# Ranking 200,000 edges: block-major one-hots made by VectorE from broadcast block numbers instead of by TensorE and ScalarE, and gate scaling moved from VectorE to ScalarE

## The chip, the cores and the metric

The kernel runs on one core of a Trainium2 chip. The metric is the device time of one execution in microseconds (us). The engines are TensorE (PE, with its weight loads shown apart as PEld), VectorE (DVE), ScalarE (ACT), GpSimd (POOL) and SyncE (SP, which here only issues DMAs). Each runs its own instructions in program order and waits for the others by semaphores.

## The reference, cut to what matters

Four graph layers are applied one after the other to 6,250 nodes of 48 features over 200,000 edges: a gated convolution followed by four attention layers, two plain convolutions, a second gated convolution, and a normalised convolution. What the change touches is the part of the two gated convolutions that depends on the edge alone, and the sorting of the edges that all layers share:

```python
src, dst = edge_index[0], edge_index[1]
gate = silu(edge_attr @ F1W + F1b) @ F2W + F2b            # [E, 40] -> [E, 48] -> [E, 48]
cw   = where(distances < CUT, 0.5 * (cos(pi * distances / CUT) + 1.0), 0.0)
msg  = (gate + logit) * h[dst] * (cw * mult[dst])[:, None]
agg  = segment_sum(msg, src, num_segments=N)
```

The kernel computes `gate * cw` once for both gated layers, beside each other (96 columns), and writes it, with the edge's attributes, keys and cutoff weight, as one record of 139 floats to the edge's place in a sorted order.

## The kernel before, in words

Nodes are cut into 49 blocks of 128. An edge belongs to a cell (block of its source, block of its destination), and edges are stored sorted by cell, in chunks of 8. The program has these stages: a start that counts the edges of every cell and fills the 148 MB record array with padding by DMA; a ranking loop that gives each edge its slot, computes its gates and scatters its record; a stage that builds one-hot matrices; and then the layers, each a spread loop and a gather-and-sum loop. The change lies in the ranking loop and in the start.

**The ranking loop.** `walk(nc, engine, NQ, steps)` writes on each engine a software pipeline of NQ = 391 turns; a turn treats 4 columns of 128 edges (CQ = 4). A step `(lag, f)` in turn k calls `f(k - lag)`, and the order of the list is the order of the engine's instructions in the turn. No scheduler reorders them. The lists are

```python
walk(nc, act, NQ, [(1, counts), (1, mlp2), (0, fill), (0, turned), (0, mlp1)])                     # L830
walk(nc, pe, NQ, [(1, mlp_1), (2, mlp_2), (0, turn), (1, row), (1, update), (0, mlp_t), (1, look)]) # L1129
walk(nc, dve, NQ, [(1, count_parts), (0, hots), (0, ea_parts), (2, gates), (1, place)])             # L1543
```

For the gates: SyncE loads the attributes (`load_ea`, L563); VectorE splits them in three bf16 parts (`ea_parts`, L1501 and L1503); TensorE turns them (`mlp_t`, L1107); ScalarE copies the turned attributes out of PSUM (`mlp1`, L819); TensorE multiplies by the first weights (`mlp_1`, L1115, three matmuls of 512 columns); ScalarE applies Silu (`mlp2`, L825); TensorE multiplies by the second weights in float32 (`mlp_2`, L1124); and VectorE multiplies the result in PSUM by the cutoff weight `w_e` and puts it into the record (`gates`, L1540 and L1541). `mlp_1(k)` waits for the copy `mlp1(k)` (semaphore `eate`), `mlp_2(k)` for the Silu and for the gates of two turns earlier (`kept`).

For the slots: VectorE makes one-hot rows of the two block numbers of each edge, edge-major (`hots`, L1410: 128 edges on the partitions, 98 columns). TensorE transposes them (`turn`, L1074) and ScalarE copies the transposes out of PSUM (`turned`, L801), which gives the block-major one-hots `sdt` (98 partitions, 4 x 128 edges). TensorE multiplies these with themselves (`row`, L1082) and with the running counts (`look`, L1091 and L1093), and adds the edges to the counts (`update`, L1100). ScalarE copies the counts (`counts`, L807), VectorE splits them (`count_parts`, L1509 and L1511) and finds the slots (`place`, L1517 to L1531).

ScalarE also fills the rest of the record (`fill`, L811 to L813). GpSimd scatters the four records of a turn by indirect DMA (`scatter`, L699) once slots, gates and fill are there.

**The start.** VectorE makes one-hots for counting, TensorE counts (98 rounds, until 196 us). Meanwhile ScalarE's and SyncE's queues issue 13 padding DMAs each (L782, L552), 5,560 KB apiece; SyncE's begin after its parameter loads. The first attribute load stands behind SyncE's 13.

Of the kernel before, what the change touches and what calls it, by code (L numbers as in the profile page):

```python
# [6 lines left out]
BF16 = mybir.dt.bfloat16  # L7
# [8 lines left out]
P = 128  # L16
# [125 lines left out]
def build(nc, a, out):  # L142
    ctx = ExitStack()
    with ctx:
# [201 lines left out]
        def halves(t, n):  # L346
# [23 lines left out]
        iota_used = sem("iota_used")  # L370
        pads_stored = sem("pads_stored")
        sd_made, sd_counted = sem("sd_made"), sem("sd_counted")
        off = {n: sem("off_" + n) for n in ("starts", "base", "ast")}
# [4 lines left out]
        q = {n: sem("rank_" + n) for n in (  # L378
            "sd", "t", "te", "mcp", "mx", "row", "look", "upd", "prod", "base", "eq", "rank", "slot",
            "ea", "eat", "eate", "hid", "act", "g", "kept", "filled")}  # L380
# [122 lines left out]
        def _(sp):  # L503
# [53 lines left out]
            stg4 = stg.rearrange("p (u j c) -> p u j c", u=U, c=RW)  # L557

            def load_ea(k, s):
                hold(sp, "sp", (q["filled"], 3 * k - 9), (q["eat"], k - 3))  # L560
                for rows, n, edges_of in edge_halves(a["edge_attr_40"]):
                    w = min(CQ, n - k * CQ) if isinstance(k, int) else CQ
                    sp.dma_start(ea_p4[rows, s, 0:w, 0, :],  # L563
                                 edges_of.rearrange("(p t) c -> p t c", t=n)[:, bass.ds(k * CQ, w), :]).then_inc(ea_staged[s], 16)

            walk(nc, sp, NQ, [(0, load_ea)])

# [211 lines left out]
        def _(act):  # L779
            act.wait_ge(cleared, 1)  # L780
            for c in range(NS // 20):
                act.dma_start(rec_flat[c * 20 + 10:c * 20 + 20].rearrange("s p c -> p s c"),  # L782
                              pad.unsqueeze(1).to_broadcast([P, 10, C8 * RW])).then_inc(pads_stored, 16)
# [6 lines left out]
            stg4 = stg.rearrange("p (u j c) -> p u j c", u=U, c=RW)  # L790
            sdt2 = sdt.rearrange("p (u c) -> p u c", u=2)
# [17 lines left out]
            def fill(k, s):  # L809
                hold(act, "act", (scattered[s], (k - s) * (16 * CQ // U)), (ea_staged[s], (k - s) * (32 // U) + 32))  # L810
# [10 lines left out]
            def mlp2(k, s):  # L821
# [206 lines left out]
        def _(pe):  # L1028
# [12 lines left out]
            pe.matmul(psv[0:NB, 3, 0:CQ * NB], ident[0:NB, 0:NB], m0[0:NB, :], start=True, stop=False, skip_group_check=True)  # L1041
            count(0, 0)
            count(1, 1)
            with pe.Fori(1, NCC // 2) as i:
                for u in range(2):
# [12 lines left out]
                      skip_group_check=True).then_inc(off["base"], 1)  # L1058
            pe.wait_ge(params_loaded, PARAMS * 16)
            for l in range(L):  # L1060
                last = pe.matmul(psv[0:H, 6, l * H:(l + 1) * H], wm_t[0:H, l * H:(l + 1) * H], wub[0:H, l * H:(l + 1) * H],
                                 start=True, stop=True)
# [4 lines left out]
            hid2 = hid.rearrange("p (u t c) -> p u t c", u=2, c=P)  # L1067

            def turn(k, s):
                r = s % 2  # L1070
                pe.wait_ge(q["sd"], k + 1)
                wait(pe, q["te"], k)
# [24 lines left out]
            def update(k, s):  # L1097
                pe.wait_ge(q["mcp"], k + 1)
# [257 lines left out]
        def _(dve):  # L1356
# [19 lines left out]
            do(dve.tensor_copy(iop[:, :], ioi[:, 1000:1001]))  # L1376
            dve.sem_inc(iota_used, 1)
            dve.wait_ge(consts_ready, 5)
            do(dve.tensor_copy(identb[:, :], ident[:, :]))
# [113 lines left out]
            def hots(k, s):  # L1493
                wait(dve, q["upd"], k - 3)
                wait(dve, q["prod"], k - 3)
                one_hots(sd4v[0:P, s], bass.ds(k * CQ, CQ), CQ).then_inc(q["sd"], 1)

            def ea_parts(k, s):

                hold(dve, "dve", (ea_staged[s], (k - s) * (32 // U) + 32))  # L1500
# [31 lines left out]

            def gates(k, s):
                r = s % 2
                dve.wait_ge(q["g"], k + 1)
                wait(dve, scattered[s], (k - s) * (16 * CQ // U))
                gv = stg4[0:P, s]
                o = psv[0:P, 6 + r, 0:CQ * W96].rearrange("p (t c) -> p t c", c=W96)
                cut = w_e[0:P, bass.ds(k * CQ, CQ)].unsqueeze(2).to_broadcast([P, CQ, H])
# [515 lines left out]
```

## Time and profile before

| what | value |
|---|---|
| median of 3 runs | 14422.83 us (14420.73 to 14424.56) |
| the profiled execution's own time | 14439.23 us |
| its span, first to last instruction | 14436.2 us |
| start, until the first attributes land | 0 to 402 us |
| ranking loop | 402 to about 2790 us |
| busy share of the whole span | PE 83%, DVE 84%, ACT 56%, POOL 46% |

The table sets the median beside one profiled execution. The span is what the rows below are taken from; durations in it are of that one execution. A busy share over the whole span is a mean over stages with different limits, so the ranking loop is read from its own window. In rows of the trace, "arena" is the one large buffer in which nearly all tiles lie, and "ps" is PSUM.

### The profile page before, as it was taken

To read this page: it belongs to the slowest core of one execution; us is meant where nothing else is said; L and a number is where in the kernel's file an instruction comes from. 1 tells how busy PE (TensorE), PEld (TensorE's weight loads), DVE (VectorE), ACT (ScalarE), POOL (GpSimd) and SP (SyncE) were. 2 spreads that over 40 slices of the span, in tenths; PEclk is the share of its full clock that TensorE was granted. 3 is DMA by queue.
4 is the path that set the end of the run, shared out by engine and by line. 5 is a ranking of instruction groups with operands and counts; after the bars stand their busy time and mean duration, and the time that the engine had idled before them with its cause. 6 is when DMAs were issued, how large, how long until landed. Compare 5 with 4: busy or idle time off the path is not lost.

```text
span 14436.2 us, 629801 instructions
## 1 busy us (share of the span) xinstructions
PE 12006.1 (83%) x196113; PEld 10166.6 (70%) x196114; DVE 12152.6 (84%) x30027; ACT 8150.1 (56%) x25978; POOL 6611.7 (46%) x7657
## 2 busy tenths in 40 slices
PE   2899999976776899979997999989996767587666
PEld 2666666765665878878887888878886666576656
DVE  5788888767888989988998899888997789688897
ACT  0344444245666688857886788868884212067630
POOL 0566666634443544435442544344441355564336
PEclk9999999998855955576555855585555578685587
DMA  9322222475898788848884888768887966589957
GB/s 380 96 60 60 60 60 60 50 163 200 282 312 248 292 224 224 224 182 268 224 224 141 309 224 223 192 243 243 227 226 229 321 201 222 137 307 312 283 186 204
DMA packets 3472104, 3003.68 MB, mean 208 GB/s; under 512 B 2332483, under 2 KB 2809876, under 8 KB 3471750
## 3 DMA queue, kind: packets, MB, share of 16 engines
q1 hardware_dynamic: 2746678, 1318.56, 34.0%
q0 software_dynamic: 236192, 860.68, 20.6%
q10 hardware_dynamic: 489008, 821.78, 15.3%
q8 instruction: 100, 1.64, 0.0%
q14 instruction: 126, 1.03, 0.0%
HBM read 1855.14 MB, written 1144.89 MB: 208 GB/s over the span
## 4 chain that ended last, share of the span: by engine, by line
PE 37%; DMA 18%; DVE 15%; issue 10%; SPq 9%; ACT 7%; DVEq 2%; ACTq 1%; POOL 1%; POOLq 0%
DMA chunk_layer_rows<-arena 7%; PE ps L1264 6%; PE ps L1124 5%; PE ps L1298 5%; PE ps L1115 5%; PE ps L1284 4%; DVE arena L1849 4%; SPq L617 3%; DMA arena<-edge_hot_b 3%; DMA chunk_rows<-arena 3%; ACT arena L985 2%; PE ps L1232 2%; PE ps L1107 2%; ACT arena L819 2%; DMA chunk_gated<-arena 2%
## 5 line engine op out<-in xcount | busy, mean ns | idle before, releaser
L1232 PE MATMUL ps<-block_tables,arena 128*128 128x98 bf16 (+2 forms) x56160 | 2480.1, 202 | 638.5 <-DVE arena L1762 330.7
L1264 PE MATMUL ps<-arena 128*128 128x49 bf16 x56160 | 2585.4, 213 | 499.2 <-DVE arena L1792 260.3
L1264 PEld LDWEIGHTS ps<-arena 128*128 128x128 fp8e4 x56160 | 2324.5, 115 | 798.2 <-issue 780.9
L1232 PEld LDWEIGHTS ps<-block_tables,arena 128*128 128x128 bf16 x56160 | 2251.0, 100 | 868.0 <-ACT arena L923 337.0
L737 POOL COPY block_tables<-arena 128x294 bf16 (+2 forms) x2340 | 1429.2, 611 | 2337.8 <-PE ps L1232 1359.0
L923 ACT ACTIVATE arena<-ps 128x392 f32<-128x392 f32 (+1 forms) x3900 | 1711.4, 480 | 1126.8 <-PE ps L1232 582.9
L699 POOL DMA_INDIRECT edge_records<-arena x1563 | 1554.6, 995 | 1233.2 <-DVE arena L1541 841.6
L985 ACT ACTIVATE arena<-arena,small 128x49 f32<-128x49 f32 x8320 | 1997.3, 323 | 100.4
L721 POOL DMA_INDIRECT arena<-chunk_layer_rows,map_a x1040 | 997.4, 959 | 1780.7 <-ACT arena L985 1689.2
L1762 DVE TENSOR_SCALAR arena<-arena,iota_row 128x1024 bf16<-128x1024 uint8 x2080 | 1563.4, 752 | 117.0 <-PE ps L1232 75.2
L1849 DVE CUSTOM_DVE_ANT_0 arena<-ps,arena 128x1024 bf16<-128x1024 f32 x1040 | 1273.2, 1224 | 342.4 <-PE ps L1298 241.8
L1776 DVE TENSOR_TENSOR arena<-arena 128x392 f32<-128x392 f32 x2340 | 1318.8, 564 | 141.8 <-PE ps L1264 94.7
L1284 PE MATMUL ps<-arena 128*128 x24960 | 1403.0, 218 | 40.4 <-DVEq L1950 30.7
L1781 DVE TENSOR_TENSOR arena<-arena 128x392 f32<-128x392 f32 x2340 | 1334.4, 570 | 81.3 <-DVE arena L1776 0.4
L1284 PEld LDWEIGHTS ps<-arena 128*128 128x128 bf16 x24960 | 1216.9, 118 | 159.1 <-issue 69.7
L750 POOL TENSOR_TENSOR arena<-arena 128x320 f32<-128x320 f32 x1040 | 848.3, 816 | 862.4 <-DMA arena<-edge_records 861.6
L957 ACT ACTIVATE arena<-arena,neg_big 128x1024 bf16<-128x1024 bf16 x1040 | 1178.3, 1133 | 4.1 <-ACT arena L923 2.5
L1298 PE MATMUL ps<-scores_turned,select_row 16*128 16x128 bf16 x8320 | 1071.3, 305 | 58.6 <-ACT scores_turned L963 6.7
L721 POOL DMA_INDIRECT arena<-chunk_gated,map_a x520 | 636.7, 1224 | 896.7 <-ACT arena L947 851.9
L940 ACT ACTIVATE arena<-arena,small 128x48 f32<-128x48 f32 x4160 | 992.4, 321 | 23.4 <-DVE small L1811 23.4
L721 POOL DMA_INDIRECT arena<-chunk_rows,map_b x780 | 788.6, 1011 | 300.3 <-issue 188.7
L1754 DVE STREAM_SHUFFLE arena<-arena 128x256 f32<-128x256 f32 x2080 | 920.1, 443 | 1.9
(322 smaller groups left out, 20050.6 us busy)
## 6 DMA issues: line engine op xcount, KB each, us to landing
arena<-node_hot_a SPq DMA_DIRECT2D x1820, 256.0 KB
chunk_layer_rows<-arena ACTq DMA_DIRECT2D x1040, 392.0 KB, 3.3
arena<-edge_hot_a SPq DMA_DIRECT2D x1560, 128.0 KB
chunk_gated<-arena ACTq DMA_DIRECT2D x520, 324.0 KB, 2.8
arena<-edge_records SPq DMA_DIRECT2D x1040, 160.0 KB
chunk_rows<-arena ACTq DMA_DIRECT2D x780, 196.0 KB, 1.9
arena<-edge_records SPq DMA_DIRECT2D x520, 196.0 KB
arena<-edge_hot_b SPq DMA_DIRECT2D x780, 128.0 KB
```

What stands on the lines that cost most here:

```text
L699: pool.indirect_dma_start(out=rec, out_offset=bass.IndirectOffsetOnAxis(ap=slot4[0:n, s, j:j + 1], axis=0), in_=stg4[0:n, s, j, :], in_off ...
L721: pool.indirect_dma_start(out=arena[:, scratch_at + o * w:scratch_at + (o + 1) * w], out_offset=None, in_=tab, in_offset=bass.IndirectOffs ...
L737: pool.tensor_copy(bt4[:, s % 4, :, 0:w], of[:, :, 0:w]).then_inc(bt_made, 1)
L923: act.activation(dst, src, ACT.Copy).then_inc(sp_ev, 1)
L985: last = act.activation(x0[:, s % 4, j, :], rows8l[:, s % 8, j, WK:WL], ACT.Copy, scale=pr[:, r * C8 + j:r * C8 + j + 1])
L1232: last = pe.matmul(psv[:, 2 * r + j // tpb, (j % tpb) * w:(j % tpb + 1) * w], ht4[:, s, j * P:(j + 1) * P], bt4[:, s, i, 0:w], start=i == ...
L1264: last = pe.matmul(to[s % 2], he4j[:, s % 4, j, :], low_part(i, s, j), start=j == 0 and i == 0, stop=j == C8 - 1 and i == 2)
L1284: last = pe.matmul(psv[:, r, j * WK:(j + 1) * WK], ht4[:, s % 4, j * P:(j + 1) * P], tab_s[:, bass.ds(b * (3 * TSW) + i * TSW, WK)], start ...
L1298: last = pe.matmul(psv[:, 4 + j // 4, (j % 4) * P:(j % 4 + 1) * P], sel[:, j * P:(j + 1) * P], s_turn[:, r * P:(r + 1) * P], start=True, s ...
L1762: dve.tensor_scalar(ht4[:, s % 4, :], kb8[:, s, :], iop[:, 0:1], None, ALU.is_equal).then_inc(ht_made, 1)
L1781: dve.tensor_tensor(x2[:, r], x1[:, r], x1h[:, r, :, :, 1], ALU.subtract).then_inc(x2_made, 1)
L1849: dve.tensor_tensor_reduce(out=junk[:, :], in0=ps[:, 4 * 512:6 * 512], in1=hn4[:, s % 4, :], scale=1.0, scalar=-BIG, op0=ALU.add, op1=ALU. ...
```

## The change

The block-major one-hots are no longer transposed from the edge-major ones. In the start TensorE transposes the block numbers themselves (26 transposes), ScalarE copies them out of PSUM (6 instructions, between its fourth and fifth padding DMA), and SyncE stores them as rows of bf16 numbers in two DRAM tables, ahead of its padding DMAs. In the ranking loop SyncE loads for each turn a row of 512 source numbers and one of 512 destination numbers, each broadcast to 49 partitions (`load_blocks`), and VectorE compares the 98 x 512 numbers with the partition's own block number (`turned`, one instruction). `turn` leaves TensorE and the old `turned` leaves ScalarE. `gates` leaves VectorE and becomes eight instructions of 48 columns on ScalarE, each with the cutoff weight of its 128 edges as a per-partition scale; it stands between `mlp2` and `fill`.

```diff
+            sdb4 = sdb.rearrange("p (u c) -> p u c", u=4)
+            def load_blocks(k, s):                                   # SyncE
+                if not (isinstance(k, int) and k < 4):
+                    hold(sp, "sp", (q["te"], k - 3))
+                for i, row in enumerate(blk_row):
+                    sp.dma_start(sdb4[i * NB:(i + 1) * NB, s, :], row.rearrange("(k t) c -> k (t c)", t=CQ)[bass.ds(k, 1), :].squeeze(0).partition_broadcast(NB)).then_inc(ea_staged[s], 16)
-            walk(nc, sp, NQ, [(0, load_ea)])
+            sp.wait_ge(blk_stored, 64)
+            walk(nc, sp, NQ, [(0, load_blocks), (0, load_ea)])
...
-            def turned(k, s):                                        # ScalarE
-                r = s % 2
-                act.wait_ge(q["t"], k + 1)
-                wait(act, q["look"], k - 1)
-                hot = psb[:, 0, r * 512:(r + 1) * 512].rearrange("p (t c) -> p t c", c=P)[:, :, 0:P]
-                act.activation(sdt2[0:2 * NB, r, :].rearrange("p (t c) -> p t c", c=P)[:, :, 0:P], hot[0:2 * NB], ACT.Copy).then_inc(q["te"], 1)
...
+            def gates(k, s):                                         # ScalarE
+                r = s % 2
+                hold(act, "act", (q["g"], k + 1))
+                for at_, of in ((C_G1, 0), (C_G2, H)):
+                    for j in range(CQ):
+                        last = act.activation(stg4[0:P, s, j, at_:at_ + H], psv[0:P, 6 + r, j * W96 + of:j * W96 + of + H], ACT.Copy,
+                                              scale=w_e[0:P, bass.ds(k * CQ + j, 1)])
+                    last.then_inc(q["kept"], 1)
...
-            walk(nc, act, NQ, [(1, counts), (1, mlp2), (0, fill), (0, turned), (0, mlp1)])
+            walk(nc, act, NQ, [(1, counts), (1, mlp2), (2, gates), (0, fill), (0, mlp1)])
...
-                for t in range(CQ):                                  # TensorE, turn
-                    last = pe.transpose(psb[0:2 * NB, 0, r * 512 + t * P:r * 512 + t * P + P], sd4v[0:P, s, t, :], identb[:, :])
-                last.then_inc(q["t"], 1)
...
-            walk(nc, pe, NQ, [(1, mlp_1), (2, mlp_2), (0, turn), (1, row), (1, update), (0, mlp_t), (1, look)])
+            walk(nc, pe, NQ, [(1, mlp_1), (2, mlp_2), (1, row), (1, update), (0, mlp_t), (1, look)])
...
+            def turned(k, s):                                        # VectorE
+                hold(dve, "dve", (ea_staged[s], (k - s) * (64 // U) + 64))
+                wait(dve, q["look"], k - 1)
+                dve.tensor_scalar(sdt2[0:2 * NB, s % 2, :], sdb4[0:2 * NB, s, :], blk_of[0:2 * NB, 0:1], None, ALU.is_equal).then_inc(q["te"], 1)
...
-            def gates(k, s):                                         # VectorE
-                dve.wait_ge(q["g"], k + 1)
-                wait(dve, scattered[s], (k - s) * (16 * CQ // U))
...
-                dve.tensor_tensor(gv[:, :, C_G1:C_G1 + H], o[:, :, 0:H], cut, ALU.mult).then_inc(q["kept"], 1)
-                dve.tensor_tensor(gv[:, :, C_G2:C_G2 + H], o[:, :, H:W96], cut, ALU.mult).then_inc(q["kept"], 1)
-            walk(nc, dve, NQ, [(1, count_parts), (0, hots), (0, ea_parts), (2, gates), (1, place)])
+            walk(nc, dve, NQ, [(1, count_parts), (0, hots), (0, turned), (0, ea_parts), (1, place)])
```

In the start:

```diff
+            for k in range(2):                                       # SyncE, ahead of its padding DMAs
+                sp.wait_ge(blk_evac, 2 * k + 2)
+                sp.dma_start(blk_row[k][0:last_c, :].rearrange("(t i) c -> i t c", i=P), blk_rows[:, k, 0:NBC - 1, :]).then_inc(blk_stored, 16)
+                sp.dma_start(blk_row[k][last_c:NQ * CQ, :], blk_rows[0:NQ * CQ - last_c, k, NBC - 1, :]).then_inc(blk_stored, 16)
...
+            for k in range(2):                                       # TensorE, between its first two counting rounds
+                for c in range(NBC):
+                    w = min(P, NQ * CQ - c * P)
+                    last = pe.transpose(psb[0:w, 4 + 2 * k + c // 8, (c % 8) * P:(c % 8 + 1) * P], kkh[:, c * P:c * P + w, k, 1], identb[:, :])
```

On ScalarE, one turn of the ranking loop before, from the copy of the counts to the copy of the turned attributes (L807 `counts`, L825 `mlp2`, L811 to L813 `fill`, L801 `turned`, L819 `mlp1`; ISA and REGISTER_ALU rows compute addresses):

```order
L807 ACTIVATE arena<-ps 49x196
L825 ACTIVATE arena<-ps,fb 96x512
L811 ACTIVATE arena<-arena 128x4x40
L812 ISA
L812 ACTIVATE arena<-arena 128x4x2
L813 ISA
L813 ACTIVATE arena<-arena 128x4
L798 REGISTER_ALU
L801 ACTIVATE arena<-ps 98x512
L819 ACTIVATE arena<-ps 120x512
```

On ScalarE, the same turn now, from the second gate on (ahead of these rows stand L828 `counts`, L846 `mlp2` and the first gate; L853 is `gates`, L832 to L834 `fill`, L840 `mlp1`):

```order
L853 ACTIVATE arena<-ps,arena 128x48
L853 ISA
L853 ACTIVATE arena<-ps,arena 128x48
L853 ISA
L853 ACTIVATE arena<-ps,arena 128x48 x5
L832 ACTIVATE arena<-arena 128x4x40
L833 ISA
L833 ACTIVATE arena<-arena 128x4x2
L834 ISA
L834 ACTIVATE arena<-arena 128x4
L838 REGISTER_ALU
L840 ACTIVATE arena<-ps 120x512
```

The copy L801 is gone; eight gate instructions stand ahead of `fill` and of the copy for `mlp_1` that follows it.

On TensorE, one turn of the loop before (L1115 `mlp_1`, L1124 `mlp_2`, L1074 `turn`, L1082 `row`, L1100 `update`, L1107 `mlp_t`):

```order
L1115 MATMUL ps<-arena,f_parts 96x512 x3
L84 REGISTER_ALU
L1124 MATMUL ps<-f,arena 128x96 x4
L1071 REGISTER_ALU
L1074 MATMUL ps<-ident_bf,arena 98x128 x4
L1082 MATMUL ps<-arena 128x128 x4
L1100 MATMUL ps<-arena 49x49 x4
L84 ISA
L1107 MATMUL ps<-ident_bf,arena 120x128 x4
```

On TensorE, the same turn now (L1145 `mlp_1`, L1154 `mlp_2`, L1112 `row`, L1130 `update`, L1137 `mlp_t`):

```order
L1145 MATMUL ps<-arena,f_parts 96x512 x3
L85 REGISTER_ALU
L1154 MATMUL ps<-f,arena 128x96 x4
L1112 MATMUL ps<-arena 128x128 x4
L1130 MATMUL ps<-arena 49x49 x4
L85 ISA
L1137 MATMUL ps<-ident_bf,arena 120x128 x4
```

The four transposes are gone from between `mlp_2` and `row`; the other steps keep their order.

## Rows read from the trace of the kernel before

**Rows 1.** Windows, ranking loop: busy PE, PEld, DVE, ACT, POOL, clock, DMA share, GB/s.

```profile
500.00:2700.00 2200.00, 2162.80 (x12616) 1525.33 (x12613) 1825.26 (x4328) 906.00 (x2526) 1435.48 (x1443) 1.00 0.23 60
```

**Rows 2.** Timeline of one turn: start, us, engine, line, operation [idle before].

```profile
1501.08 1.68 PE L1115 MATMUL ps<-arena,f_parts 120*96 120x512 bf16 x3
...
1502.69 2.02 PE L1124 MATMUL ps<-f,arena 97*128 97x96 f32 x8
...
1504.34 0.58 PEld L1074 LDWEIGHTS ps<-ident_bf,arena 128*98 128x98 bf16 x4
1504.50 0.63 PE L1074 MATMUL ps<-ident_bf,arena 128*98 128x128 bf16 x4
1504.82 0.47 PEld L1082 LDWEIGHTS ps<-arena 98*128 98x128 bf16 x4
...
1505.17 0.60 ACT L801 ACTIVATE arena<-ps 98x512 bf16<-98x512 bf16 x1 [1.27 <-PE ps L1074]
...
1506.52 0.60 ACT L819 ACTIVATE arena<-ps 120x512 bf16<-120x512 bf16 x1 [0.75 <-PE ps L1107]
...
1507.16 1.68 PE L1115 MATMUL ps<-arena,f_parts 120*96 120x512 bf16 x3
```

**Rows 3.** Groups, 500 to 2700 us: count | busy us, mean ns | idle before.

```profile
L1540 DVE TENSOR_TENSOR arena<-ps,arena 128x192 f32<-128x192 f32 x360 | 128.7, 357 | 158.8 <-PE ps L1124 158.8
L1541 DVE TENSOR_TENSOR arena<-ps,arena 128x192 f32<-128x192 f32 x360 | 124.9, 347 | 0.0
```

**Rows 4.** Timeline, the first turn on ScalarE.

```profile
402.22 0.34 ACT L811 ACTIVATE arena<-arena 128x160 f32<-128x160 f32 x1 [193.20 <-DMA arena<-in_edge_attr]
...
402.66 0.57 ACT L801 ACTIVATE arena<-ps 98x512 bf16<-98x512 bf16 x1
```

**Rows 5.** ScalarE's groups by shape over the whole span.

```profile
L923 ACT ACTIVATE arena<-ps 128x392 f32<-128x392 f32 x2860 | 1309.8, 496 | 859.8 <-PE ps L1232 389.4 <-DMA chunk_layer_rows<-arena 275.5 <-DMA chunk_rows<-arena 186.6
L940 ACT ACTIVATE arena<-arena,small 128x48 f32<-128x48 f32 x4160 | 992.4, 321 | 23.4 <-DVE small L1811 23.4
L825 ACT ACTIVATE arena<-ps,fb 96x512 f32<-96x512 f32 x391 | 267.2, 684 | 613.9 <-PE ps L1115 609.0 <-issue 4.9
```

**Rows 6.** Timelines of ScalarE: a gated loop and a spread loop.

```profile
3902.27 1.90 ACT L940 ACTIVATE arena<-arena,small 128x48 f32<-128x48 f32 x8
...
3603.20 0.44 ACT L923 ACTIVATE arena<-ps 128x324 f32<-128x324 f32 x1 [0.23 <-PE ps L1232]
3603.53 0.43 ACT L923 ACTIVATE arena<-ps 128x324 f32<-128x324 f32 x1
```

**Rows 7.** Address instructions of ScalarE's queue at L812: ns min/median/max.

```profile
L812 ACTq FUSED_REGOPS  x384: 64/64/74, 423.2 to 2759.9; - x192
```

**Rows 8.** Groups: VectorE comparing with a partition's scalar, from the page.

```profile
L1762 DVE TENSOR_SCALAR arena<-arena,iota_row 128x1024 bf16<-128x1024 uint8 x2080 | 1563.4, 752 | 117.0 <-PE ps L1232 75.2
```

**Rows 9.** SyncE's queue, its waits in the ranking loop, 500 to 2700 us.

```profile
SPq L461 <- PE ps L1107: 889.5, 358, 2.6
SPq L461 <- ACT arena L813: 628.0, 361, 1.8
```

**Rows 10.** Windows: the start.

```profile
195.00:402.00 207.00, 4.35 (x37) 3.21 (x37) 11.76 (x49) 0.33 (x1) 0.00 (x0) 1.00 0.98 371
```

**Rows 11.** DMA queues: packets, MB, share of 16 engines, from the page.

```profile
q1 hardware_dynamic: 2746678, 1318.56, 34.0%
```

**Rows 12.** TensorE's 128x49 groups at 0 to 195, 3860 to 4500, 11900 to 12200 us.

```profile
L1036 PE MATMUL ps<-arena 128*49 128x49 bf16 x1552 | 86.9, 221 | 102.2 <-DVE arena L1410 102.2
...
L1264 PE MATMUL ps<-arena 128*128 128x49 bf16 x5160 | 249.0, 217 | 60.5 <-issue 33.8 <-DVE arena L1792 25.1
...
L1264 PE MATMUL ps<-arena 128*128 128x49 bf16 x1560 | 62.0, 201 | 35.2 <-DVE arena L1792 16.6 <-issue 8.3 <-DMA arena<-edge_hot_b 8.2
```

**Rows 13.** Windows: the granted clock of the second and third of those stretches.

```profile
3860.00:4500.00 640.00, 451.32 (x10298) 406.76 (x10298) 566.36 (x1506) 439.31 (x1938) 272.08 (x217) 0.50 1.10 312
...
11900.00:12200.00 300.00, 217.13 (x6382) 190.58 (x6378) 283.03 (x794) 100.17 (x202) 134.06 (x270) 0.91 0.64 215
```

More of the change, by code:

```diff
@@ L47 @@
 ET = NCC * CC
+NBC = -(-NQ * CQ // P)
 RW = 139
@@ L159, in build @@
         hot_na = dram("node_hot_a", [NS * P, BT], BF16)
+        blk_row = [dram(n, [NQ * CQ, P], BF16) for n in ("source_blocks", "destination_blocks")]
         hot_ea = dram("edge_hot_a", [NS * P, BT], U8)
@@ L241, in build @@
         neg_big = sb("neg_big", [P, 1])
+        blk_of = sb("block_of_partition", [P, 2])
         vec = {n: sb("v_" + n, [P, H]) for n in ("gn", "bn", "gamma", "beta", "b1", "b2", "b3")}
@@ L291, in build @@
         sels = prep(3 * NS)
+        sdb = prep(4 * CQ * P // 2, BF16)
         astr = prep(2 * NS)
@@ L297, in build @@
         pieces = arena[:, src_at:src_at + 2 * KPIECE * P]
+        blk_rows = arena[:, src_at:src_at + 2 * NBC * P // 2].bitcast(BF16).rearrange("p (k t c) -> p k t c", k=2, c=P)
         wm_t, wub, wmu = (prep(L * H) for _ in range(3))
@@ L371, in build @@
         pads_stored = sem("pads_stored")
+        blk_turned, blk_evac, blk_stored = sem("edge_blocks_turned"), sem("edge_blocks_evac"), sem("edge_blocks_stored")
         sd_made, sd_counted = sem("sd_made"), sem("sd_counted")
@@ L378, in build @@
         q = {n: sem("rank_" + n) for n in (
-            "sd", "t", "te", "mcp", "mx", "row", "look", "upd", "prod", "base", "eq", "rank", "slot",
+            "sd", "te", "mcp", "mx", "row", "look", "upd", "prod", "base", "eq", "rank", "slot",
             "ea", "eat", "eate", "hid", "act", "g", "kept", "filled")}
@@ L550, in _ @@
             sp.dma_start(xs3[0:LAST, NB - 1, :], a["x"][(NB - 1) * P:N, :]).then_inc(nodes_loaded, 16)
+            last_c = (NBC - 1) * P
+            for k in range(2):
+                sp.wait_ge(blk_evac, 2 * k + 2)
+                sp.dma_start(blk_row[k][0:last_c, :].rearrange("(t i) c -> i t c", i=P), blk_rows[:, k, 0:NBC - 1, :]).then_inc(blk_stored, 16)
+                sp.dma_start(blk_row[k][last_c:NQ * CQ, :], blk_rows[0:NQ * CQ - last_c, k, NBC - 1, :]).then_inc(blk_stored, 16)
             for c in range(NS // 20):
@@ L781, in _ @@
             for c in range(NS // 20):
+                if c == 4:
+                    for k in range(2):
+                        for i in range(2):
+                            act.wait_ge(blk_turned, 2 * k + i + 1)
+                            n = (8, NBC - 1 - 8)[i]
+                            got = act.activation(blk_rows[:, k, 8 * i:8 * i + n, :], psb[:, 4 + 2 * k + i, 0:n * P].rearrange("p (t c) -> p t c", c=P), ACT.Copy)
+                        w = NQ * CQ - (NBC - 1) * P
+                        got.then_inc(blk_evac, 1)
+                        act.activation(blk_rows[0:w, k, NBC - 1, :], psb[0:w, 5 + 2 * k, (NBC - 9) * P:(NBC - 8) * P], ACT.Copy).then_inc(blk_evac, 1)
                 act.dma_start(rec_flat[c * 20 + 10:c * 20 + 20].rearrange("s p c -> p s c"),
@@ L790, in _ @@
             stg4 = stg.rearrange("p (u j c) -> p u j c", u=U, c=RW)
-            sdt2 = sdt.rearrange("p (u c) -> p u c", u=2)
             eat2 = eat.rearrange("p (u t c) -> p u t c", u=2, c=P)
@@ L809, in fill @@
             def fill(k, s):
-                hold(act, "act", (scattered[s], (k - s) * (16 * CQ // U)), (ea_staged[s], (k - s) * (32 // U) + 32))
+                hold(act, "act", (scattered[s], (k - s) * (16 * CQ // U)), (ea_staged[s], (k - s) * (64 // U) + 64))
                 act.activation(stg4[0:P, s, :, 0:R], ea_p4[0:P, s, :, 0, :], ACT.Copy, scale=0.1).then_inc(q["filled"], 1)
@@ L1042, in _ @@
             count(0, 0)
+            kkh = kk.bitcast(BF16).rearrange("p (t k h) -> p t k h", k=2, h=2)
+            for k in range(2):
+                for c in range(NBC):
+                    w = min(P, NQ * CQ - c * P)
+                    last = pe.transpose(psb[0:w, 4 + 2 * k + c // 8, (c % 8) * P:(c % 8 + 1) * P], kkh[:, c * P:c * P + w, k, 1], identb[:, :])
+                    if c in (7, NBC - 1):
+                        last.then_inc(blk_turned, 1)
             count(1, 1)
@@ L1059, in _ @@
             pe.wait_ge(params_loaded, PARAMS * 16)
+            pe.wait_ge(blk_evac, 4)
             for l in range(L):
@@ L1067, in _ @@
             hid2 = hid.rearrange("p (u t c) -> p u t c", u=2, c=P)
[L1069 to L1072, printed above, removed]
-                for t in range(CQ):
-                    last = pe.transpose(psb[0:2 * NB, 0, r * 512 + t * P:r * 512 + t * P + P], sd4v[0:P, s, t, :], identb[:, :])
-                last.then_inc(q["t"], 1)
             def row(k, s):
@@ L1097, in update @@
             def update(k, s):
-                pe.wait_ge(q["mcp"], k + 1)
+                hold(pe, "pe", (q["sd"], k + 1), (q["mcp"], k + 1))
                 for t in range(CQ):
@@ L1377, in _ @@
             dve.sem_inc(iota_used, 1)
+            do(dve.tensor_scalar(blk_of[:, 1:2], iop[:, 0:1], float(NB), -float(NB), ALU.is_ge, ALU.mult))
+            do(dve.tensor_tensor(blk_of[:, 0:1], iop[:, 0:1], blk_of[:, 1:2], ALU.add))
             dve.wait_ge(consts_ready, 5)
@@ L1496, in hots @@
                 one_hots(sd4v[0:P, s], bass.ds(k * CQ, CQ), CQ).then_inc(q["sd"], 1)
+            sdb4 = sdb.rearrange("p (u c) -> p u c", u=4)
+            sdt2 = sdt.rearrange("p (u c) -> p u c", u=2)
+            def turned(k, s):
+                hold(dve, "dve", (ea_staged[s], (k - s) * (64 // U) + 64))
+                wait(dve, q["look"], k - 1)
+                dve.tensor_scalar(sdt2[0:2 * NB, s % 2, :], sdb4[0:2 * NB, s, :], blk_of[0:2 * NB, 0:1], None, ALU.is_equal).then_inc(q["te"], 1)
             def ea_parts(k, s):
-                hold(dve, "dve", (ea_staged[s], (k - s) * (32 // U) + 32))
+                hold(dve, "dve", (ea_staged[s], (k - s) * (64 // U) + 64))
                 dve.tensor_tensor(ea_p4[0:P, s, :, 1, :], ea_p4[0:P, s, :, 0, :], ea_pih[0:P, s, :, 0, :, 1], ALU.subtract).then_inc(q["ea"], 1)
@@ L1531, in place @@
                 dve.tensor_tensor(slot4[0:P, s, :], l_base[0:P, r * CQ:(r + 1) * CQ], rank[0:P, r * CQ:(r + 1) * CQ], ALU.add).then_inc(q["slot"], 1)
-            def gates(k, s):
-                r = s % 2
-                dve.wait_ge(q["g"], k + 1)
-                wait(dve, scattered[s], (k - s) * (16 * CQ // U))
-                gv = stg4[0:P, s]
-                o = psv[0:P, 6 + r, 0:CQ * W96].rearrange("p (t c) -> p t c", c=W96)
-                cut = w_e[0:P, bass.ds(k * CQ, CQ)].unsqueeze(2).to_broadcast([P, CQ, H])
-                dve.tensor_tensor(gv[:, :, C_G1:C_G1 + H], o[:, :, 0:H], cut, ALU.mult).then_inc(q["kept"], 1)
-                dve.tensor_tensor(gv[:, :, C_G2:C_G2 + H], o[:, :, H:W96], cut, ALU.mult).then_inc(q["kept"], 1)
-            walk(nc, dve, NQ, [(1, count_parts), (0, hots), (0, ea_parts), (2, gates), (1, place)])
+            walk(nc, dve, NQ, [(1, count_parts), (0, hots), (0, turned), (0, ea_parts), (1, place)])
             dve.wait_ge(off["base"], 1)
```

## The prediction, made before the changed kernel was run

> **What bounds the kernel now.** I read the windows first, to find the stage that the change works in. In the ranking loop TensorE is busy 2162.8 of 2200 us, VectorE 1825.3, GpSimd 1435.5 and ScalarE 906.0, and the DMA engines are used to 0.23 [rows 1]. So here TensorE sets the pace; the reader is to see that ScalarE, at 41%, looks like the engine with room. Next the timeline of one turn, since a busy share does not tell an order. From one `mlp_1` to the next, 1501.08 to 1507.16, a turn takes 6.08 us [rows 2]; there are 391 turns. In it `mlp_1` and `mlp_2` stand first, the last matmul of `mlp_2` ends at 1502.69 + 2.02 = 1504.71, then come the four transposes of `turn`, 1504.34 to 1504.82 on the weight loads, 0.48 us [rows 2]. Last, ScalarE's copy L819 ends at 1507.12 and the next `mlp_1`, which needs it, starts at 1507.16 [rows 2]. That hand-over is the point to watch: TensorE arrives at it just as ScalarE delivers, so nothing may be put in front of that copy for free.
>
> **What the change removes.** From TensorE 0.48 us a turn; if TensorE's own work stayed the limit, a turn would be 6.08 - 0.48 = 5.60. From ScalarE the 0.60 us copy L801 [rows 2]. From VectorE the two gate products, 357 + 347 ns [rows 3].
>
> **What it adds on VectorE.** One comparison of 98 x 512. The nearest row is the same operation on 1024 columns from bytes, 752 ns [rows 8]; that bounds it at 0.75 us from above, nothing from below, and I take half of it, 0.38, for half the columns. VectorE is busy 1825.3 / 361 = 5.06 us a turn; even with 0.75 more and nothing credited for the gates it stays at 5.81, below the turn found next. It costs nothing here.
>
> **What it adds on SyncE.** Two more DMA issues a turn. SyncE waits (889.5 + 628.0) / 361 = 4.20 of a turn's 6.08 us [rows 9], so two issues with their address work take 1.88, and four at most 3.8. The loads run up to four turns ahead, so their landing is hidden; the 98 packets of 1 KB meet DMA engines that are used to a quarter [rows 1]. Nothing again, unless a broadcast takes longer than three turns to land.
>
> **What it adds on ScalarE, and where.** Eight gates a turn, between `mlp2` and `fill`. They wait for `mlp_2(k-2)` of the same turn, and behind them in ScalarE's queue stand `fill(k)` and the copy `mlp1(k)`, for which TensorE's `mlp_1` of the next turn waits. Before, VectorE had the gates, and nothing that TensorE needed at once stood behind them. So a ring closes within one turn: `mlp_1`, `mlp_2`, the gates, `fill`, the copy, the next `mlp_1`. A turn cannot be shorter than it, whatever TensorE saves. Its length:
>
> - `mlp_1`'s start to `mlp_2`'s end: 1504.71 - 1501.08 = 3.63 us [rows 2].
> - From TensorE's end to ScalarE's start: `turn` ends at 1504.50 + 0.63 = 1505.13 and L801 starts at 1505.17, 0.04 [rows 2]; in two of four turns the wait sits on an address instruction of 64 ns [rows 7], so 0.03 more on average: 0.07.
> - Eight gates of 128x48 from PSUM with a per-partition scale. No row has just this. From above: L940 has the same shape and a per-partition operand but reads SBUF; eight in a row take 1.90 [rows 6] with 0.321 for one [rows 5], so starts lie (1.90 - 0.321) / 7 = 0.226 apart. From PSUM: L923 takes 0.496 us for 392 columns and 0.44 for 324 [rows 5, 6], 0.85 ns a column, so 48 columns about 0.20; the per-partition bias of L825 costs 684 - 600 = 84 ns against L801's 0.60 us [rows 2]; together 0.29. A neighbour starts before the first ends: L923's pair starts 0.33 apart at 0.44 each [rows 6], 0.11 of overlap. That gives 0.18 apart. Between 0.18 and 0.226 I take 0.20, nearer to the PSUM rows, since the operand comes from there: 8 x 0.20 = 1.60 us.
> - `fill`: from L811's start to the next instruction, 402.22 to 402.66, 0.44 [rows 4].
> - The copy, and TensorE's answer to it: 1506.52 to 1507.16, 0.64, say 0.65 [rows 2].
>
> The sum is 3.63 + 0.07 + 1.60 + 0.44 + 0.65 = 6.39 us, against 6.08: 0.31 a turn, and 391 x 0.31 = 121 us lost. TensorE's saving of 0.48 then turns into waiting before `mlp_1`. What fills the ring's shadow fits: TensorE has 5.60 - 3.63 = 1.97 of other work against 2.76 of waiting; VectorE's longest run, 5.81, and GpSimd's four scatters, 1435.5 / 361 = 3.98 busy, are shorter than a turn.
>
> The Trainium skill (ScalarE: Activation LUTs, section on what ACT_TABLE_LOAD costs) gives an ACTIVATE 186 ns plus 0.833 ns a column, about 93 ns more for a per-partition pointer operand, and about 93 ns of overlap with its neighbour. For 48 columns that is an estimate of 0.226 between starts, which the eight L940 rows show too, 0.226; with it the ring would be 6.60 and the result about 14632 us. The page's formula makes no difference between PSUM and SBUF as the source; L923's rows come out up to 45 ns below it, and the sum above goes by rows alone.
>
> **The start.** SyncE's padding, the DMA engines' full load (0.98) until 402 us [rows 10], now has four stores ahead of it: 3,128 packets of 256 bytes. The mean packet of this queue takes 0.340 x 16 x 14436.2 us / 2746678 = 28.6 ns of one engine [rows 11]; 3,128 x 28.6 / 16 = 5.6 us. I take 6; from 0 (if the queue fills a gap) to 12. The 26 transposes and six copies lie at about 30 us beside 400 us of padding and are hidden.
>
> **The sum.** 121 + 6 = 127 us on the profiled execution's own 14439.2 gives 14566; that execution stands 16.4 above the median of 14422.8, so in terms of the median 14550.
>
> **The rivals.**
>
> (B) Cheap gates, and TensorE remains the limit: faster. If PSUM sources with a scale pointer could start as close as a plain 48-column copy, 0.20 - 0.11 = about 0.10 apart, the ring would be 3.63 + 0.07 + 0.80 + 0.44 + 0.65 = 5.59, and TensorE's 5.60 decides: 391 x 0.48 = 188 gained, less 6: 14241. The point from which it goes this way is 8c = 6.08 - 4.79 = 1.29, c = 0.161. For it speaks only that the needed cut from 0.20 is a fifth; against it the 84 ns that a pointer costs in L825, and that eight L940 show 0.226. A gate at 0.15 to 0.165 lands within 0.2% of 14423, which is about what a measurement can tell from no change.
>
> (C) Dearer gates: slower still. The first four gates of a turn each stand behind an address instruction of 64 ns [rows 7]. If these are not hidden, and the SBUF price holds, the gates take 8 x 0.226 + 4 x 0.064 = 2.06, the ring 6.85, and 391 x 0.77 + 6 = 307: 14730. Against it: the wait that holds up the gates is long over by the second of them, so the queue can compute an address while the gate ahead still runs; for it: rows 4 are of the first turn, which has no address instructions, so no row here decides it.
>
> (D) The clock. TensorE now idles before `mlp_1`; were its clock to fall for that, the ring would grow by microseconds. But the shape 128x49 takes 221 ns in the start and 217 where the granted clock is 0.50, against 201 at 0.91 [rows 12, 13]: though the clock column says 1.00 for the start and the loop [rows 1, 10], matmuls there already last as at the lower level (1.2 GHz), and there is nothing to lose. That it rises instead, with less matmul work in a longer turn, I leave out.
>
> **How the numbers follow.** The ring with c between 0.18 and 0.226: 0.75. C: 0.11. B: 0.07. Break-even gates: 0.05. D or late broadcasts: 0.02. The likeliest one's own range is 391 x (6.23 - 6.08) = 59 to 391 x (6.60 - 6.08) = 203, with 0 to 12 for the start: 14482 to 14638. For 8 in 10 I widen it to 14470 to 14700: the upper end takes in the half of C in which only two of the four address instructions show (391 x 0.65 + 6 = 260: 14683), and left out are B, the break-even, D and the other half of C, 0.195. Faster by over 0.2% 0.07, within it 0.05, slower 0.88.
>
> **What would show it right or wrong.** Right: `mlp_1` starts some 6.4 us apart; TensorE idles near 0.8 us a turn, put down to the ScalarE copy L840; ScalarE's eight gates follow `mlp_2`'s end at once and take 1.4 to 1.9 us; the other stages keep their lengths. Wrong: turns of 5.6 us with TensorE full (B), gaps between the gates with address instructions in them (C), VectorE's comparison waiting for a DMA, or a changed time after the ranking loop.

## The result, and the profile after

The changed kernel took 14572.7 us in the median (14562.5 to 14575.9) against 14423.7 for the kernel before, run beside it: ratio 1.0102, 95% interval 1.0084 to 1.0119. It is slower by 1.0%, as forecast (14550).

The window of the ranking loop answers to [rows 1] (busy us of PE, PEld, DVE, ACT, POOL, granted clock, DMA share, GB/s):

```profile
500.00:2700.00 2200.00, 1908.39 (x10619) 1299.94 (x10620) 1608.19 (x3767) 1165.66 (x4792) 1506.22 (x1371) 0.50 0.27 73
```

TensorE has fallen from 98% to 87%, VectorE from 83% to 73%, ScalarE has risen only to 53%. No engine is full any more: that is how a ring of hand-overs looks in a table of busy shares. How long a turn is, the first and last start of `mlp_1` tell, 390 turns apart (ns min/median/max, then the starts). First the kernel before, then the changed one:

```profile
L1115 PE MATMUL ps<-arena,f_parts x1173: 631/659/662, 404.6 to 2783.3; 120*96 120x512 bf16 x196
```

```profile
L1145 PE MATMUL ps<-arena,f_parts x1173: 631/660/662, 410.9 to 2914.8; 120*96 120x512 bf16 x196
```

A turn was (2783.3 - 404.6) / 390 = 6.10 us and is 6.42; the loop starts 6.3 us later and its last `mlp_1` 131.5 us later. The spans differ by 14569.7 - 14436.2 = 133.5, so all but 2 us of the loss lies in the start and the ranking loop.

One turn of the changed kernel, the timeline that answers to [rows 2] (L853 the gates, L832 to L834 `fill`, L840 the copy for `mlp_1`):

```profile
1500.55 1.68 PE L1145 MATMUL ps<-arena,f_parts 120*96 120x512 bf16 x3 [0.79 <-ACT arena L840]
...
1502.15 2.02 PE L1154 MATMUL ps<-f,arena 97*128 97x96 f32 x8
...
1504.31 1.64 ACT L853 ACTIVATE arena<-ps,arena 128x48 f32<-128x48 f32 x8 [1.36 <-PE ps L1154]
...
1504.83 0.68 PE L1137 MATMUL ps<-ident_bf,arena 128*120 128x128 bf16 x4
...
1505.79 0.39 ACT L832 ACTIVATE arena<-arena 128x160 f32<-128x160 f32 x1
...
1506.21 0.64 ACT L840 ACTIVATE arena<-ps 120x512 bf16<-120x512 bf16 x1
...
1506.98 1.67 PE L1145 MATMUL ps<-arena,f_parts 120*96 120x512 bf16 x3 [0.86 <-ACT arena L840]
```

Read it as one chain. `mlp_2` ends at 1504.17; ScalarE, which had waited 1.36 us for it, starts the gates 0.14 us later; `fill` follows after 1.48, the copy after another 0.42; `mlp_1` starts 0.77 after the copy began. TensorE had the transposes L1137 ready for that copy at 1505.51, and the copy only began at 1506.21. The waits of the same window (total us, times, longest) say it for all turns:

```profile
ACT arena L846 <- PE ps L1145: 552.5, 343, 1.7
ACT arena L853 <- PE ps L1154: 483.4, 343, 1.5
...
PE ps L1145 <- ACT arena L840: 291.6, 342, 0.9
PEld ps L1145 <- ACT arena L840: 261.9, 256, 1.1
```

ScalarE waits for TensorE, then TensorE for ScalarE, in every turn: 291.6 / 342 = 0.85 us of TensorE's.

### The profile page after: what moved, and what is told of

It is laid out like the page before. It is cut to its first block, busy times and chain, and to the rows that moved or that the text cites. A ratio compares the mean times of both kernels' runs of the same rounds, so it can differ in the third digit from the quotient of the medians.

```text
span 14569.7 us, 632667 instructions
## 1 busy us (share of the span) xinstructions
PE 11844.8 (81%) x194575; PEld 9984.2 (69%) x194576; DVE 12026.6 (83%) x29638; ACT 8503.4 (58%) x28722; POOL 6766.4 (46%) x7657
## 3 DMA queue, kind: packets, MB, share of 16 engines
q8 instruction: 100, 1.64, 0.0%
## 4 chain that ended last, share of the span: by engine, by line
PE 33%; DMA 19%; DVE 14%; issue 12%; SPq 10%; ACT 8%; DVEq 2%; ACTq 1%; POOL 1%; POOLq 0%
PE ps L1294 7%; DMA chunk_layer_rows<-arena 7%; PE ps L1314 5%; PE ps L1328 5%; PE ps L1154 4%; PE ps L1145 4%; SPq L637 3%; DMA arena<-edge_hot_b 3%; DVE arena L1879 3%; DMA chunk_rows<-arena 3%; DMA arena<-node_hot_a 2%; ACT arena L1015 2%; PE ps L1262 2%; SPq L617 2%; PE ps L1174 2%
## 5 line engine op out<-in xcount | busy, mean ns | idle before, releaser
L719 POOL DMA_INDIRECT edge_records<-arena x1563 | 1718.0, 1099 | 1202.2 <-ACT arena L834 412.9
L853 ACT ACTIVATE arena<-ps,arena 128x48 f32<-128x48 f32 x3128 | 642.5, 317 | 550.9 <-PE ps L1154 550.9
```

The costliest lines, as they stand in the source:

```text
L719: pool.indirect_dma_start(out=rec, out_offset=bass.IndirectOffsetOnAxis(ap=slot4[0:n, s, j:j + 1], axis=0), in_=stg4[0:n, s, j, :], in_off ...
```

## The experiments

The theory is the ring: a turn is as long as what stands, in series, between one `mlp_1` and the next, and ScalarE's order put the gates in there. The rivals blame the amount of ScalarE's work, the broadcast loads, or GpSimd. For each run the turn comes from the first and last start of `mlp_1`, over 390. The kernel before ran beside each group of runs: 14430.0 us in the median of 7 with e1 to e4, 14427.7 of 13 with e5 to e7. Such differences of a few us between groups are not the kernels'.

**e1: the same instructions, the gates last in ScalarE's turn.**

```diff
-walk(nc, act, NQ, [(1, counts), (1, mlp2), (2, gates), (0, fill), (0, mlp1)])
+walk(nc, act, NQ, [(1, counts), (1, mlp2), (0, fill), (0, mlp1), (2, gates)])
```

> Edit: on ScalarE the eight gates stand last in the turn, behind fill and the copy for mlp_1; nothing else differs from the changed kernel. Theory (the ring: the copy for the next mlp_1 waits behind the gates): the ring opens, and a turn falls from 6.42 us to what TensorE or GpSimd need by themselves, 5.6 to 5.8 us; 391 turns x 0.6 to 0.8 = 240 to 320 us less: 14250 to 14330 us, faster than both kernels. Rival 1 (the amount: ScalarE's 1.5 us of gates or the broadcast loads cost the time wherever they stand): within 20 us of 14573. Rival 2 (GpSimd, which now gets the gates later, becomes the limit): turns of 5.9 to 6.2 us, 14350 to 14480.

Measured: 14285.2 us, ratio to before 0.9901 (0.9884 to 0.9917). The turn is 5.70 us. `mlp_1`'s starts and the waits of 500 to 2600 us:

```profile
L1145 PE MATMUL ps<-arena,f_parts x1173: 631/659/662, 410.2 to 2631.3; 120*96 120x512 bf16 x196
```

```profile
ACT arena L832 <- DMA edge_records<-arena: 375.2, 359, 2.4
...
PE ps L1145 <- ACT arena L840: 26.3, 106, 1.6
```

TensorE's wait for the copy has fallen from 292 us to 26. Nothing was taken away, only moved, and the time went from 1% above before to 1% below it: the order cost 288 us, not the amount. Instead `fill` now waits for the DMA of the scatter of four turns earlier; that is what later gates trigger, and it is mostly hidden.

**e2: the gates back on VectorE; only the one-hots changed.** The two products of L1540 and L1541 return to VectorE, between `ea_parts` and `place`:

```diff
-walk(nc, act, NQ, [(1, counts), (1, mlp2), (2, gates), (0, fill), (0, mlp1)])
+walk(nc, act, NQ, [(1, counts), (1, mlp2), (0, fill), (0, mlp1)])
-walk(nc, dve, NQ, [(1, count_parts), (0, hots), (0, turned), (0, ea_parts), (1, place)])
+walk(nc, dve, NQ, [(1, count_parts), (0, hots), (0, turned), (0, ea_parts), (2, gates), (1, place)])
```

> Edit: the gates go back to VectorE, two products as before the change; the one-hots still come from broadcast rows. Theory (the ring alone makes the change slower; the one-hot part is a gain): TensorE's own 5.60 us a turn or VectorE's 5.1 + 0.34 = 5.4 us of work set the pace: turns of 5.6 to 5.8 us, 14423 + 6 - 391 x (0.3 to 0.5) = 14235 to 14315 us. Rival (broadcast loads or VectorE's comparison cost something that the trace does not show): not under 14400.

Measured: 14265.3 us, ratio 0.9887 (0.9870 to 0.9903). Window 500 to 2600 us, starts of `mlp_1` (L1136 here):

```profile
500.00:2600.00 2100.00, 2061.74 (x11472) 1403.43 (x11471) 1910.44 (x4811) 711.48 (x2220) 1576.64 (x1481) 0.50 0.31 82
```

```profile
L1136 PE MATMUL ps<-arena,f_parts x1173: 634/659/661, 410.0 to 2622.4; 120*96 120x512 bf16 x196
```

The turn is 5.67 us and TensorE is at 98% again. So the broadcast loads and VectorE's comparison cost nothing that counts, and the one-hot part alone gains 1.1%. It also gives the size of what TensorE was rid of: 6.10 - 5.67 = 0.43 us a turn.

**e3: four gates of 2 x 48 columns at the same place.**

```diff
-for at_, of in ((C_G1, 0), (C_G2, H)):
-    for j in range(CQ):
-        last = act.activation(stg4[0:P, s, j, at_:at_ + H], psv[0:P, 6 + r, j * W96 + of:j * W96 + of + H], ACT.Copy, scale=...)
-    last.then_inc(q["kept"], 1)
+for j in range(CQ):
+    last = act.activation(stg4[0:P, s, j, C_G1 - 1:C_G2 + H].rearrange("p (i c) -> p i c", i=2)[:, :, 1:H + 1],
+                          psv[0:P, 6 + r, j * W96:(j + 1) * W96].rearrange("p (i c) -> p i c", i=2), ACT.Copy, scale=...)
+last.then_inc(q["kept"], 2)
```

> Edit: four gates of 2 x 48 columns in the place of eight of 48, at the same place in ScalarE's queue. Theory (ring): the stretch from the first gate to fill falls from 1.48 us to 4 x (0.19 + 0.04) = 0.92, and the turn falls by the same, one for one: 6.42 - 0.56 = 5.86 us; 391 x 0.56 = 219 less: about 14354 us (14330 to 14390). Rival (TensorE waits for something else, the gates only lie beside it): no change, 14560 to 14585.

Measured: 14330.6 us, ratio 0.9931 (0.9915 to 0.9948); turn (2676.9 - 409.1) / 390 = 5.81. Starts of `mlp_1`, and the timeline of one turn:

```profile
L1145 PE MATMUL ps<-arena,f_parts x1173: 634/659/662, 409.1 to 2676.9; 120*96 120x512 bf16 x196
```

```profile
1504.82 1.04 ACT L852 ACTIVATE arena<-ps,arena 128x96 f32<-128x96 f32 x4 [1.46 <-PE ps L1154]
...
1505.73 0.35 ACT L832 ACTIVATE arena<-arena 128x160 f32<-128x160 f32 x1
```

From the first gate to `fill` it is now 0.91 us instead of 1.48, 0.57 less; the turn fell by 0.61. The remaining 0.03 to 0.04 lies at the end of the ring: over the turns of 500 to 2600 us the copy takes 0.61 us instead of 0.64 on average, and `mlp_1` starts 0.68 after its beginning instead of 0.72; why the copy is shorter was not tested. The theory holds; the rival (no change) falls.

**e4: the other half alone: gates on ScalarE, one-hots still transposed.** The kernel before, with only the gates moved (the same eight, between `mlp2` and `fill`):

```diff
-walk(nc, act, NQ, [(1, counts), (1, mlp2), (0, fill), (0, turned), (0, mlp1)])
+walk(nc, act, NQ, [(1, counts), (1, mlp2), (2, gates), (0, fill), (0, turned), (0, mlp1)])
```

> Edit: the kernel before, with only the gates moved to ScalarE (eight, between mlp2 and fill); TensorE still transposes the one-hots and ScalarE still copies them. Theory (ring): the copy of the transposes, 0.60 less an overlap of 0.09, stands in the ring too, between fill and the copy for mlp_1: 6.42 + 0.5 = 6.9 us a turn, 0.83 more than before: 391 x 0.83 = 325 more: about 14750 us (14700 to 14790). Rival (load: ScalarE's busy time of 4.0 us is far below a turn of 6.1, TensorE stays the limit): 14424 within 30 us.

Measured: 14737.1 us, ratio 1.0214 (1.0197 to 1.0231); turn 6.91. Starts of `mlp_1`, the window of 500 to 2600 us, and ScalarE's end of a turn:

```profile
L1124 PE MATMUL ps<-arena,f_parts x1173: 631/659/662, 403.8 to 3097.5; 120*96 120x512 bf16 x196
```

```profile
500.00:2600.00 2100.00, 1821.42 (x10638) 1284.07 (x10637) 1354.37 (x3037) 1180.96 (x4560) 1216.67 (x1216) 1.00 0.21 53
```

```profile
1503.93 1.64 ACT L832 ACTIVATE arena<-ps,arena 128x48 f32<-128x48 f32 x8 [1.46 <-PE ps L1133]
...
1505.42 0.39 ACT L811 ACTIVATE arena<-arena 128x160 f32<-128x160 f32 x1
...
1505.84 0.64 ACT L801 ACTIVATE arena<-ps 98x512 bf16<-98x512 bf16 x1
...
1506.31 0.65 ACT L819 ACTIVATE arena<-ps 120x512 bf16<-120x512 bf16 x1
```

The old copy L801 lies in the ring from 1505.84 to 1506.31, 0.47 us, and the turn is 0.49 longer than in the changed kernel. ScalarE is busy 1180.96 of 2100 us there, 56%, and the order of its work still sets the pace. So the two halves of the change work against each other: beside the kernel before, the one-hots alone (e2) gain 165 us and the gates alone (e4) lose 307. The sum, a loss of 142, is close to what the whole change lost (149). The one-hots are worth as much with the gates in the ring (14737.1 - 14572.7 = 164), but for another reason: without the gates it is TensorE's transposes that go, with them it is L801 that leaves the ring. The loop also starts at 403.8 here, without the tables of block numbers, against 409 to 411 in every kernel that has them.

**e5: `fill` ahead of the gates.**

```diff
-walk(nc, act, NQ, [(1, counts), (1, mlp2), (2, gates), (0, fill), (0, mlp1)])
+walk(nc, act, NQ, [(1, counts), (1, mlp2), (0, fill), (2, gates), (0, mlp1)])
```

> Edit: fill stands ahead of the gates on ScalarE instead of behind them; the gates stay ahead of the copy for mlp_1. Theory (ring, a sum of what stands between mlp_2 and the next mlp_1): fill's 0.42 us leaves the ring and is done while ScalarE waits for mlp_2; a turn falls from 6.42 to 6.00 us, 391 x 0.42 = 164 less: about 14409 us (14390 to 14440), back to the kernel before although all instructions of the change are there. Rival (fill is hidden, or waits for the scatter of four turns earlier when it comes sooner): 14540 to 14585.

Measured: 14401.7 us (10 runs), ratio 0.9983 (0.9974 to 0.9993); turn 6.00, as expected to the hundredth:

```profile
L1145 PE MATMUL ps<-arena,f_parts x1173: 631/659/662, 409.3 to 2749.8; 120*96 120x512 bf16 x196
```

Swapping two neighbours in ScalarE's list is worth 171 us, because one of them can be done while ScalarE waits for `mlp_2` anyway.

**e6: four wide gates, and last.** Both edits of e1 and e3.

> Edit: both: four gates of 2 x 48 columns, and last in ScalarE's turn. In e1_gates_last a turn is 5.70 us, not TensorE's 5.60: fill waits for the scatter's DMA (375 us in all), and the counts come behind the gates. Theory (the late gates hold up scatter and counts): gates 0.6 us shorter give turns of 5.60 to 5.65 us: 391 x 0.05 to 0.1 less than 14285: 14245 to 14270 us, level with or a little under e2_gates_on_vector. Rival (GpSimd's four scatters, 5.1 to 5.7 us a turn, set the 5.70): 14275 to 14300.

Measured: 14283.0 us, ratio 0.9901 (0.9885 to 0.9918): no better than e1 to what can be told. Its starts of `mlp_1`, its window and its waits of 500 to 2600 us:

```profile
L1145 PE MATMUL ps<-arena,f_parts x1173: 631/659/661, 409.7 to 2620.8; 120*96 120x512 bf16 x196
```

```profile
500.00:2600.00 2100.00, 2061.44 (x11477) 1404.55 (x11477) 1735.19 (x4076) 1081.13 (x3703) 1461.99 (x1481) 0.50 0.32 82
```

```profile
POOL edge_records L719 <- ACT arena L852: 198.9, 236, 0.9
ACT arena L832 <- DMA edge_records<-arena: 75.5, 136, 1.9
```

The wait for the scatter fell from 375 us to 76, and the turn from 5.70 to 5.67, the same as in e2. Two kernels with different second limits end on one number, and in both TensorE is busy 98%: 5.67 us is its own pace (some 0.1 us a turn of idle time in it, as in the kernel before), not the 5.60 that I had. The time lies in the rival's range, 14275 to 14300, and not in the theory's, 14245 to 14270; but the rival's reason, GpSimd as the limit, does not hold, for GpSimd itself waited for the gates 236 times in the window's 371 turns. Some 10 us more were missed behind the loop: the loop of e6 ends 10.5 us before that of e1, but their spans differ by 2. From the last `mlp_1` to the end it is 11656 us in e6 and 11647 in e1; over all nine traces it lies between 11623 and 11657, so 10 us is less than what executions differ by there.

**e7: VectorE's comparison in a slower form.**

```diff
-dve.tensor_scalar(sdt2[...], sdb4[...], blk_of[0:2 * NB, 0:1], None, ALU.is_equal)
+dve.tensor_tensor(sdt2[...], sdb4[...], blk_of[0:2 * NB, 0:1].to_broadcast([2 * NB, CQ * P]), ALU.is_equal)
```

> Edit: VectorE's comparison of the 98 x 512 block numbers is written with two tensor operands (the block of the partition broadcast along the columns) instead of one tensor and a scalar; the changed kernel else. It should take 0.55 to 0.7 us instead of 0.34. Theory for the time: VectorE has 1.7 us of waiting a turn, so no change: 14555 to 14590 us. For GpSimd's scatter issue, whose mean rose from 0.995 to 1.100 us with the change (about one of four takes 1.4 to 1.6 us, when it runs beside the one-hots and this comparison): if VectorE's fast form of the comparison holds GpSimd up, the mean falls back to about 1.00; if it is the broadcast loads or the one-hots, it stays at 1.10.

Measured: 14571.8 us, as the changed kernel's 14572.7. The comparison takes twice as long, and GpSimd's scatters of 500 to 2600 us longer, not shorter:

```profile
L1536 DVE TENSOR_TENSOR arena<-arena,block_of_partition 98x512 bf16<-98x512 bf16 x327 | 221.6, 678 | 0.0
```

```profile
L719 POOL DMA_INDIRECT edge_records<-arena x1310 | 1544.5, 1179 | 558.5 <-issue 368.5 <-ACT arena L853 190.0
```

0.34 us more on VectorE in every turn cost nothing, so VectorE is off the ring. Neither outcome expected for GpSimd came: the mean neither fell back to 1.00 nor stayed at 1.10. The idea that the fast form of the comparison is what holds up GpSimd has fallen.

The best kernels are e2 (14265.3) and e1 and e6 (14283 to 14285), 1.0 to 1.1% under the kernel before; their intervals overlap.

## Why the prediction was right, step by step

- **The ring decides.** Right, and shown by e1, e5 and e3: moving the gates behind the copy takes 0.72 us off a turn, moving `fill` out 0.42, shortening the gates 0.61.
- **Its length, 6.39.** Measured 6.42, from terms that were off both ways, so that the agreement to 0.03 is partly luck. Means over the turns of 500 to 2600 us, with the predicted terms in brackets: `mlp_1` to `mlp_2`'s end 3.63 (3.63); TensorE's end to the first gate 0.18 (0.07); eight gates to `fill` 1.48 (1.60); `fill` 0.42 (0.44); copy and answer 0.72 (0.65). Together two terms were 0.18 too low and two 0.14 too high. The first of them was taken from the copy L801, which started after 0.04; the first gate starts 0.133 after `mlp_2` in 163 turns, and 0.228 in the 164 in which an address instruction stands ahead of it.
- **A gate's price.** L853 takes 317 ns, and eight take 1.64: starts (1.64 - 0.317) / 7 = 0.189 apart, between the bounds 0.18 and 0.226 and nearer to the PSUM rows than I chose. By the formula of the Trainium skill (ScalarE: Activation LUTs, section on what ACT_TABLE_LOAD costs) starts would lie an estimated 0.226 apart. The trace agrees for L940 [rows 6], but not here, where they lie some 37 ns closer (read start by start, 0.225 there and 0.186 here). L940 reads SBUF and has a bias as its per-partition operand, the gates read PSUM and have a scale; which of the two makes the difference no run shows.
- **TensorE's saving.** 0.48 predicted from the weight loads; 6.10 - 5.67 = 0.43 by e2 and e6. The rest of rival B's arithmetic was right: with the ring open a turn is TensorE's own pace.
- **VectorE and SyncE free.** Right. The comparison takes 0.34 us (0.38), and only in the first turn does VectorE wait for a DMA before it. SyncE, with (900.6 + 337.2) / 343 = 3.61 us of waiting a turn, is busy 2.81 (at most 3.8):

```profile
SPq L467 <- ACT arena L834: 900.6, 342, 2.8
SPq L467 <- DVE arena L1536: 337.2, 343, 1.3
```

- **The start, 6 us.** Right: 6.3. SyncE's four stores take from 212.50 to 216.10 of its queue, ahead of the padding, and the last padding DMA lands 5.5 us later than before, at 406.6 instead of 401.1 (the prediction's sum was 5.6).
- **Rival C** (address instructions between the gates): they are there, three between the gates of every turn at 46 ns, but while the gate ahead still runs: the first two starts lie 0.199 apart and all others 0.183 to 0.184, so three of them cost some 0.016 us a turn. A fourth stands ahead of the first gate in half of the turns and delays it by 0.095 us.

```profile
L853 ACTq FUSED_REGOPS  x1344: 46/46/66, 431.3 to 2892.3; - x192
```

- **Rival D** (the clock): nothing lost; `mlp_1`'s matmuls last 660 ns as before (659).
- **The sum** came out at 127 for 133.5 between the profiled executions. Between the medians it is 149: the kernel before was profiled in an execution 16 us above its median and the changed one (14571.6) in one 1 us below its own, so the 16.4 that I took off had to do with one execution and not with the kernels. The predicted 127 and the 149 both lie within the interval of the ratio (some 25 us to either side).

## What to carry to other kernels

An engine at 41% is not a place to put work until you have looked at what stands behind that place in its queue and who waits for it. If one engine's instruction waits for a second engine, and the second engine's next step waits for something queued behind that instruction, everything between them adds to the turn, however idle both are on average. Move such work to the end of the turn, or put in front of it what can be done during the wait: here the order alone was worth 288 us, twice what the change lost.

## What the runs showed of the hardware that was not expected

- **The clock column and the matmuls.** The same 512-column matmuls last 659 to 660 ns in this loop whether the window gives a granted clock of 1.00 ([rows 1], e1) or 0.50 (the changed kernel, e2). The window of e1:

```profile
500.00:2600.00 2100.00, 2051.64 (x11421) 1396.54 (x11421) 1739.11 (x4056) 1293.27 (x5161) 1570.58 (x1474) 1.00 0.31 82
```

  So in this stage the column's 1.00 does not mean the higher level (2.4 GHz); durations of one shape are the better witness, as the prediction read them. The column differs because a trace's record of the clock begins at its first entry, and ahead of that the column reads 1.00. The first entry is at 33.6 us in the changed kernel, but only behind the loop in the kernel before (3442.6 us) and e1 (2917.7 us). What a 1.00 ahead of the first entry is worth, the changed kernel's counting matmuls show, 128x49, in the windows 0 to 33.5 us (column 1.00, no entry yet), 33.7 to 37 (1.00, recorded) and 40 to 195 us (0.50):

```profile
L1066 PE MATMUL ps<-arena 128*49 128x49 bf16 x16 | 0.9, 221 | 24.7 <-DVE arena L1442 24.7
...
L1066 PE MATMUL ps<-arena 128*49 128x49 bf16 x36 | 1.3, 187 | 1.6 <-DVE arena L1442 1.6
...
L1066 PE MATMUL ps<-arena 128*49 128x49 bf16 x1456 | 81.5, 221 | 73.4 <-DVE arena L1442 73.4
```

  221 ns ahead of the first entry is the 221 ns of the recorded 0.50, the lower level (1.2 GHz).
- **GpSimd's scatter issue and VectorE.** An issue usually takes 0.97 us, but in the changed kernel one in five (259 of the 1307 that start between 500 and 2600 us) takes 1.4 to 1.6 when it runs beside VectorE's one-hots L1442, comparison L1536 and the two splits of the attributes that follow (L1541, L1543):

```profile
1501.67 1.62 POOL L719 DMA_INDIRECT edge_records<-arena  x1 [0.30 <-issue]
...
1501.89 0.55 DVE L1442 TENSOR_TENSOR arena<-iota_col,arena 128x392 bf16<-128x392 f32 x1
...
1502.37 0.34 DVE L1536 TENSOR_SCALAR arena<-arena,block_of_partition 98x512 bf16<-98x512 bf16 x1
1502.63 0.31 DVE L1541 TENSOR_TENSOR arena<-arena 128x160 f32<-128x160 f32 x1
...
1502.98 0.32 DVE L1543 TENSOR_TENSOR arena<-arena 128x160 f32<-128x160 f32 x1
```

  With a longer comparison (e7) the mean rises further, 1.100 to 1.179 us; in e3 and e6, where the issues fall elsewhere in the turn, it is 0.994 and 0.987. So GpSimd's issue depends on what VectorE runs beside it. The comparison is not needed for it: in the kernel before, which has none, 23 of 1377 issues in the same stretch take 1.5 to 1.9 us. In all nine traces every issue over 1.2 us reaches into both splits, and in the changed kernel 226 of the 259 end within 40 ns of the second one's end, as the one above does (1503.29 and 1503.30). Which of the four operations does it, or whether it takes several in a row, stays open. In the changed kernel it cost no time, since GpSimd is not on the ring.
